# Gather spot, cell numbers and late tails of the first product in a four-layer graph network kernel

### Which function is being tuned?

```python
h = jnp.maximum(_layernorm(x), 0.0)
x = x + segment_sum(take(h * W0, src), dst)          # first product
h = jnp.maximum(_layernorm(x), 0.0)
x = x + sage(h, edge_index, ...)                     # two products, 64 -> 128 -> 64
h = jnp.maximum(_layernorm(x), 0.0)
x = x + edge_softmax_layer(h, edge_attr, src, dst)   # segment max, exp, sum
h = jnp.maximum(_layernorm(x), 0.0)
x = x + mean_of_linear(h, ...)                       # fourth product
```

### Which lines change?

The gather of listed rows for the first product is issued before scatter group 20 instead of 8 (`GET_AT`), the additions to `extra` from group 60 instead of 40 (`ADD_AT`). The cell numbers are worked out right after the last step of the sort's codes, ahead of the list arithmetic; they wait for four, later for eight, of ScalarE's copies. `late0` becomes nine steps on VectorE and four on ScalarE (root, square, high cast, middle cast), in a loop in which four batches are under way at a time, with buffers of their own. The square and the two casts run on ScalarE.

```diff
-        GET_AT, ADD_AT = 8, 40
+        GET_AT, ADD_AT = 20, 60
@@ after marks["code"]
+            dve.wait_ge(l_cp, 4)
+            link(V.tensor_scalar(hw, c16[:, 1::2], float(-FIRST), None, ALU.add))
+            link(V.tensor_copy(lw, c16[:, 0::2]))
...
+            link(V.tensor_scalar(hw, row, 8, None, ALU.logical_shift_left))
+            dve.wait_ge(l_cp, 8)
+            link(V.tensor_copy(val[:, :], colT[1]))
+            marks["cell"] = link(V.tensor_tensor(idx[:, :], hw, ll, ALU.bitwise_or))
@@ after the list arithmetic
-            dve.wait_ge(l_cp, 8)
-            link(V.tensor_copy(val[:, :], colT[1]))
...
-            marks["cell"] = link(V.tensor_tensor(idx[:, :], hw, ll, ALU.bitwise_or))
@@ VectorE, late tails
-            def late0(m):
+            def late_sum(m):
                 ext = lists_c[5][m % 2]
                 dve.wait_ge(s_ext[m % 2], ext_due(0, m))
+                marks["late", m] = step(V.tensor_tensor(rows7(xs, m), rows7(xs, m), ext[:, :, 0:F], ALU.add))
                 col = has[:, m * B7:(m + 1) * B7].unsqueeze(2)
-                link(V.tensor_tensor(col, col, ext[:, :, F:XW], ALU.add))
-                marks["ext", 0, m] = link(V.tensor_tensor(rows7(xs, m), rows7(xs, m), ext[:, :, 0:F], ALU.add))
-                norm(rows7(xs, m), hrow[:, :, :])
-                marks["tab", 1, m] = split(hrow[:, :, :], tab[1], m)
+                marks["ext", 0, m] = step(V.tensor_tensor(col, col, ext[:, :, F:XW], ALU.add))
+            def late_var(m):
+                dve.wait_ge(n_sq, m + 1)
+                marks["lvar", m] = step(V.tensor_reduce(n_var[m % 2], n_sqr, AX.X, ALU.add))
+            def late_mean(m):
+                dve.wait_ge(s_prep, max(marks["late", m], marks["lcen", m - 1] if m else 0))
+                marks["lmean", m] = step(V.tensor_reduce(mean7[:, :], rows7(xs, m), AX.X, ALU.add))
+            def late_scale(m):
+                dve.wait_ge(n_root, m + 1)
...
+                marks["lrs", m] = step(V.reciprocal(rs7[:, :], n_sd[m % 2]))
+            def late_rest(m):
+                dve.wait_ge(n_hi, m + 1)
...
+                marks["lrest", m] = step(V.tensor_tensor(n_low[m % 2], n_h[m % 2], rows7(tab[1], m), ALU.subtract))
+            def late_centre(m):
+                dve.wait_ge(s_prep, max(marks["lmean", m], marks["lh", m - 3] if m >= 3 else 0))
+                marks["lcen", m] = step(V.scalar_tensor_tensor(n_cen[m % 3], each(mean7[:, :]), -1.0 / F, rows7(xs, m), ALU.mult, ALU.add))
+            def late_h(m):
...
+                marks["lh", m] = step(V.scalar_tensor_tensor(n_h[m % 2], n_cen[m % 3], 0.0, each(rs7[:, :]), ALU.max, ALU.mult))
+            def late_low(m):
+                dve.wait_ge(n_mid, m + 1)
+                marks["tab", 1, m] = step(V.tensor_tensor(rows7(tab[1], m, 2 * F, F3), n_low[m % 2], rows7(tab[1], m, F, 2 * F), ALU.subtract))
+            def late_all():
+                for i in range(NBAT + 4):
+                    for part, m in ((late_sum, i), (late_var, i - 1), (late_mean, i), (late_scale, i - 2), (late_rest, i - 3),
+                                    (late_centre, i), (late_h, i - 2), (late_low, i - 4)):
+                        if 0 <= m < NBAT:
+                            part(m)
+                dve.wait_ge(s_prep, steps[0])
@@ ScalarE, late tails
-            for m in range(NBAT):
-                root()
-                act.wait_ge(s_prep, marks["tab", 1, m])
-                keep_rows(tab[1], m)
+            for i in range(NBAT + 4):
+                for part, m in ((late_root, i - 1), (late_mid, i - 3), (late_square, i), (late_high, i - 2), (late_keep, i - 4)):
+                    if 0 <= m < NBAT:
+                        part(m)
```

More of the change, by code:

```diff
@@ L174, in gnn_kernel @@
         mean7, var7, sd7, rs7 = [sb(n, [P, B7]) for n in ("mean7", "var7", "sd7", "rs7")]
+        block7 = [batch[:, a * B7 * F:(a + 1) * B7 * F].rearrange("p (t c) -> p t c", t=B7) for a in range(8)]
+        n_cen, n_sqr, n_h, n_low = block7[0:3], block7[3], block7[4:6], block7[6:8]
         def at(a, n, dt=fp32):
@@ L229, in gnn_kernel @@
         veq, vtmp = [a[:, :, :].rearrange("p a c -> p (a c)") for a in part4]
+        n_var, n_sd = [(a[:, :], vtmp[:, b:b + B7]) for a, b in ((var7, 0), (sd7, 8))]
         wk = [at(a * KC * 4, KC * 4) for a in range(7)]
@@ L278, in gnn_kernel @@
         s_var, s_root = sem("s_var"), sem("s_root")
+        n_sq, n_root, n_hi, n_mid = sem("n_sq"), sem("n_root"), sem("n_hi"), sem("n_mid")
         f_le = [sem(f"f_le{h}") for h in range(4)]
@@ L511, in _ @@
             marks["code"] = link(V.tensor_scalar(keyA[:, 1::2], wk[4], basep[:, 0:1], None, ALU.add))
+            dve.wait_ge(l_cp, 4)
+            ints = [a[:, 0:C].bitcast(i32) for a in [wk[5]] + fb[1:] + fa[0:3]]
+            hw, lw, ht, hl, lt, ll, row = ints
+            sum_ = fa[3][:, 0:C]
+            c16 = colT[0].bitcast(i16)
+            link(V.tensor_scalar(hw, c16[:, 1::2], float(-FIRST), None, ALU.add))
+            link(V.tensor_copy(lw, c16[:, 0::2]))
+            link(V.tensor_scalar(ht, hw, 8, None, ALU.arith_shift_right))
+            link(V.tensor_scalar(hl, hw, P - 1, 1, ALU.bitwise_and, ALU.logical_shift_left))
+            link(V.tensor_scalar(lt, lw, 7, None, ALU.arith_shift_right))
+            link(V.tensor_scalar(ll, lw, P - 1, None, ALU.bitwise_and))
+            link(V.scalar_tensor_tensor(sum_, ll, float(T), lt, ALU.mult, ALU.add))
+            link(V.scalar_tensor_tensor(row, ht, float(P * T), sum_, ALU.mult, ALU.add))
+            link(V.tensor_scalar(lw, hw, 7, 1, ALU.arith_shift_right, ALU.bitwise_and))
+            link(V.tensor_tensor(ll, hl, lw, ALU.bitwise_or))
+            link(V.tensor_scalar(hw, row, 8, None, ALU.logical_shift_left))
+            dve.wait_ge(l_cp, 8)
+            link(V.tensor_copy(val[:, :], colT[1]))
+            marks["cell"] = link(V.tensor_tensor(idx[:, :], hw, ll, ALU.bitwise_or))
             def segments(a):
@@ L535, in _ @@
             link(V.tensor_tensor(first[:, 0:1], first[:, 0:1], basep[:, 1:2], ALU.add))
-            dve.wait_ge(l_cp, 8)
-            ints = [a[:, 0:C].bitcast(i32) for a in fb + fa[0:3]]
-            hw, lw, ht, hl, lt, ll, row = ints
-            sum_ = fa[3][:, 0:C]
-            link(V.tensor_copy(val[:, :], colT[1]))
[L542 to L553, removed]
-            marks["cell"] = link(V.tensor_tensor(idx[:, :], hw, ll, ALU.bitwise_or))
             dve.wait_ge(s_din, 16)
@@ L758, in tail0, with step @@
                 link(V.tensor_tensor(rows7(xs, m), rows7(xs, m), aggs[:, m % 2, :, 0:F], ALU.add))
-            def late0(m):
+            def step(ins):
+                steps[0] += 1
+                ins.then_inc(s_prep, 1)
+                return steps[0]
+            def late_sum(m):
                 ext = lists_c[5][m % 2]
                 dve.wait_ge(s_ext[m % 2], ext_due(0, m))
+                marks["late", m] = step(V.tensor_tensor(rows7(xs, m), rows7(xs, m), ext[:, :, 0:F], ALU.add))
@@ L763, in late0 @@
                 col = has[:, m * B7:(m + 1) * B7].unsqueeze(2)
-                link(V.tensor_tensor(col, col, ext[:, :, F:XW], ALU.add))
-                marks["ext", 0, m] = link(V.tensor_tensor(rows7(xs, m), rows7(xs, m), ext[:, :, 0:F], ALU.add))
-                norm(rows7(xs, m), hrow[:, :, :])
-                marks["tab", 1, m] = split(hrow[:, :, :], tab[1], m)
-            dve.wait_ge(s_gate, 64)
+                marks["ext", 0, m] = step(V.tensor_tensor(col, col, ext[:, :, F:XW], ALU.add))
@@ new lines, in late_var @@
+            def late_var(m):
[6 more added lines that the diff above has]
+                dve.wait_ge(n_root, m + 1)
+                if m:
+                    dve.wait_ge(s_prep, marks["lh", m - 1])
+                marks["lrs", m] = step(V.reciprocal(rs7[:, :], n_sd[m % 2]))
@@ new lines, in late_rest @@
+            def late_rest(m):
+                dve.wait_ge(n_hi, m + 1)
+                if m >= 2:
+                    dve.wait_ge(s_prep, marks["tab", 1, m - 2])
+                marks["lrest", m] = step(V.tensor_tensor(n_low[m % 2], n_h[m % 2], rows7(tab[1], m), ALU.subtract))
+            def late_centre(m):
+                dve.wait_ge(s_prep, max(marks["lmean", m], marks["lh", m - 3] if m >= 3 else 0))
+                marks["lcen", m] = step(V.scalar_tensor_tensor(n_cen[m % 3], each(mean7[:, :]), -1.0 / F, rows7(xs, m), ALU.mult, ALU.add))
@@ new lines, in late_h @@
+            def late_h(m):
+                dve.wait_ge(s_prep, max(marks["lrs", m], marks["lrest", m - 2] if m >= 2 else 0))
+                marks["lh", m] = step(V.scalar_tensor_tensor(n_h[m % 2], n_cen[m % 3], 0.0, each(rs7[:, :]), ALU.max, ALU.mult))
[9 more added lines that the diff above has]
+                dve.wait_ge(s_prep, steps[0])
@@ L811, in _ @@
             tail0(NBAT - 1)
-            for m in range(NBAT):
-                late0(m)
+            late_all()
             link(V.tensor_scalar(dinv[:, :], has[:, :], 1.0, None, ALU.max))
```

(19 more changed lines are left out.)

### Where does the old version spend its time?

How to read it: one execution, slowest core, us unless ns; L and a number is a source line. 1 busy time by engine, 2 the same in 40 slices (tenths; PEclk the granted TensorE clock), 3 DMA queues, 4 the chain that set the end, 5 groups by cost and what they waited for, 6 DMA issues and landing times.

```text
span 6792.9 us, 129349 instructions
## 1 busy us (share of the span) xinstructions
PE 5199.7 (77%) x47386; PEld 4664.9 (69%) x47387; DVE 4658.1 (69%) x6434; ACT 3734.0 (55%) x3046; POOL 3315.8 (49%) x3412
## 2 busy tenths in 40 slices
PE   0046558888888726999999999756888888788886
PEld 0012137777777726999999999755777777777776
DVE  9846558888888767888887888634555555555554
ACT  0101137777777625887777787401555455454565
POOL 0467777777777721000000000277777777777730
PEclk9988779999999968999999999877999999899998
DMA  9988987777777636666676666434777777676785
GB/s 350 353 244 262 285 281 237 238 232 239 241 239 235 186 95 170 193 198 193 193 195 181 194 200 195 134 82 107 157 153 160 152 154 151 144 157 147 159 140 112
DMA packets 1691090, 1314.15 MB, mean 193 GB/s; under 512 B 920211, under 2 KB 1555092, under 8 KB 1690032
## 3 DMA queue, kind: packets, MB, share of 16 engines
q1 hardware_dynamic: 872085, 948.47, 47.3%
q10 hardware_dynamic: 705808, 299.82, 18.6%
q0 software_dynamic: 112592, 57.76, 5.2%
HBM read 833.36 MB, written 311.54 MB: 169 GB/s over the span
## 4 chain that ended last, share of the span: by engine, by line
PE 41%; DVE 7%; ACT 5%; issue 4%; DMA 3%; POOL 3%; DVEq 1%; SPq 0%; ACTq 0%; POOLq 0%
PE pair L1653 22%; PE pair L1773 8%; PE wide L1797 6%; ACT u L1547 3%; POOL u L1154 3%; ACT batch L1547 1%; DMA extra<-hi_b,tsel 1%; PE wide L1836 1%; DMA u<-zrows,stage 1%; DVE u L921 1%; DMA u<-cells 1%; DVEq L417 1%; DVE batch L986 1%; DVE u L618 0%; ACT u L1404 0%
## 5 line engine op out<-in xcount | busy, mean ns | idle before, releaser
L1653 PE MATMUL pair<-tab,u 128*128 128x192 bf16 (+1 forms) x29106 | 2537.7, 247 | 186.7 <-ACT u L1404 181.1
L1653 PEld LDWEIGHTS pair<-tab,u 128*128 128x128 bf16 x29106 | 2467.5, 98 | 208.4 <-ACT u L1404 184.1
L1404 ACT ACTIVATE u<-u 128x1792 bf16<-128x1792 uint8 (+1 forms) x1360 | 2272.3, 1701 | 434.6 <-PE pair L1653 211.9
L1154 POOL DMA_INDIRECT u<-zrows,stage x1664 | 1611.7, 969 | 1315.7 <-DMA zrows<-batch 783.2
L1119 POOL DMA_INDIRECT cells<-val,idx x1664 | 1614.0, 970 | 754.4 <-issue 490.7
L618 DVE TENSOR_REDUCE u<-u 128x1792 bf16<-128x1792 uint8 (+1 forms) x838 | 1673.7, 2020 | 396.0 <-PE pair L1653 258.5
L1773 PE MATMUL pair<-u 128*128 x4880 | 941.8, 351 | 399.0 <-DVE u L921 380.7
L1773 PEld LDWEIGHTS pair<-u 128*128 128x128 f32 x4880 | 858.4, 204 | 474.7 <-issue 473.2
L1547 ACT ACTIVATE u<-u 128x1792 bf16<-128x1792 uint8 x317 | 524.7, 1684 | 309.6 <-PE wide L1797 303.0
L1613 PE MATMUL wide<-u,wbd 128*128 128x512 f32 x840 | 511.1, 700 | 193.1 <-DMA u<-in_ea 97.6
L1797 PE MATMUL wide<-u 128*128 128x193 bf16 x5544 | 521.5, 246 | 36.3 <-ACT u L1547 30.0
(11 more groups left out here) (270 smaller groups left out, 4374.7 us busy)
## 6 DMA issues: line engine op xcount, KB each, us to landing
u<-cells SPq DMA_DIRECT2D x2100, 224.0 KB, 3.1
cells<-zt SPq DMA_DIRECT2D x100, 1568.0 KB, 15.7
u<-in_ea SPq DMA_DIRECT2D x420, 256.0 KB
ex_d<-u ACTq DMA_DIRECT2D x420, 256.0 KB
u<-ex_d SPq DMA_DIRECT2D x208, 512.0 KB
u<-gate_d SPq DMA_DIRECT2D x420, 64.1 KB
u<-gate_d ACTq DMA_DIRECT2D x420, 64.0 KB
cells<-val,idx POOLq DMA_INDIRECT x1664
```

The source lines that it names most:

```text
L1154: pool.indirect_dma_start(out=ring3[:, slot, k, :], out_offset=None, in_=zrows, in_offset=bass.IndirectOffsetOnAxis(ap=stage[:, st, c:c + ...
L1404: return S.activation(to, of, ACT.Copy)
L1653: mm = M(acc(p, t // 2 * 2 + b)[:, 0:width], ring[:, q % nr, (b * CK + k) * P:(b * CK + k + 1) * P], table[:, j, 0:width], start=j == 0 an ...
```

### How long did it take before?

| what | us |
|---|---|
| DVE: last step ahead of list arithmetic and cell numbers ends (L511) | 214.95 |
| DVE: list arithmetic (L517 to L535), then cell numbers (L541 to L554) | about 19.5, then 17 |
| ACT: eight copies of edge columns (L1344), from and to | 217.4 to 223.4 |
| POOL: first scatter starts | 252.1 |
| scatters in 250 to 300, in 300 to 350, in 2300 to 2430 us | 28, 37, 104 |
| store of `trow` is issued; the gather that waits for it starts | 312.7; 383.2 |
| DVE: last step of the backward scan (L755) starts | 2338.7 |
| DVE idle before casts (L618) for loads of `cells`, from 2300 us on, the four longest | 7.1, 12.8, 24.8, 23.9 |
| late tails, first to last | 2470.8 to 2573.6 |
| TensorE busy between 2470 and 2574 us, granted clock there | 0.00, 0.50 |

### What happened to the run time?

The edit saved 1.1% of the run time.

The changed kernel took 6717.32 us, the median of four runs (6711.77 to 6719.82), beside 6793.59 us for the kernel before. The ratio is 0.9887, with a 95% interval of 0.987 to 0.9904. A second set of runs, on another occasion, gave 0.9887 again (0.9872 to 0.9902). The prediction was 6725 us.

What follows compares the result with a forecast made beforehand. The prediction took GpSimd's scatters, then fourteen late tails alone on VectorE, to bound the kernel up to the first product's end. It summed 6794.8 - 42 - 29 = 6724 us and predicted 6725 us, between 6709 and 6748.

Steps and rivals of the forecast that it cites:

- The scatters bound the first product: Up to the end of the first product, GpSimd's scatters, the last at 2428.3 us, are the bound and stay it.
- the 60 us: Some 60 us of load waits around and behind the backward scan's last steps, more than the 42 us won.
- 42 us from the scatters: GpSimd's scatters before the first product's end: 32.3 us of standing go, and 10 us come from an earlier start.
- The other 10 us: Gain counted at the end of the scatters from starting about 14 us earlier, since the first scatters are slow.
- The 14 us: Earlier scatter start: cell numbers move ahead of about 20 us of list arithmetic, less some 5.5 us of waiting.
- VectorE's wait for ScalarE's copies: At the moved cell numbers, VectorE waits some 5.5 us for ScalarE's copies.
- 29 us from the tails: Fourteen late tails alone on VectorE, with TensorE idle: 74 us against 103 us, so 29 us less.
- the time of one batch: In the late tails on VectorE: seven operations of 0.62 us, two small ones and gaps, about 5.0 us, from 7.34 us.
- 5.0 and 74 us forecast: Late tails: about 5.0 us a batch; fourteen batches and some 4 us to fill and drain are 74 us.
- All that was won reaches the end: Behind the late tails: the 42 us and 29 us are both taken whole off the kernel's 6794.8 us.
- a warning that loads or stores of the next product might collide: After the first product: less gain may arrive if loads or row stores of the next product collide; no size given.

### Why the prediction of the time was right, though two of its terms were not

The main cause of the measured 76 us is that two stretches in which TensorE stood became shorter. The last scatter of edge counts, for which the first product waits, came 39 us earlier, mostly because GpSimd no longer stands 32.3 us for a table store in the middle of its scatters. The normalization of 14 batches between the first and second product took 56.4 us instead of 103.8 us. Of these 87 us, 10 us were given back in the last layer of the profiled execution.

- **The scatters bound the first product: right.** With the gather of listed rows moved alone, the kernel took 33 us less. With a quarter of the scatters left out on top of the whole change, the first product ended another 17 us earlier. So the room behind the scatters was about 57 us, near the 60 us that the prediction read from the waits for loads of cells, and enough for all that was won.
- **42 us from the scatters: 39 us measured.** The 32.3 us of standing went entirely. The other 10 us were to come from scatters that start 14 us earlier; they start 11.8 us earlier. The 14 us are 20 us of list arithmetic less 5.5 us of waiting, but the trace of before has 17 us of list arithmetic. With the cell numbers put back in their old place in the changed kernel, the last scatter came 3 to 7 us later. The same move made alone on the kernel before was worth nothing (ratio 0.9999, 0.999 to 1.0008): GpSimd then waited 46.3 us instead of 32.3 us for the same store. The prediction added the two parts as if each stood alone; it held because both were made.
- **VectorE's wait for ScalarE's copies: right.** 5.5 us were foreseen, 5.55 us is what the trace has. The forward scan began 6.3 us later, and nothing of it reached the end of the product.
- **29 us from the tails, as the normalization batches are called: mis-sized, 47 us measured.** The step that failed is the time of one batch: 5.0 us were reckoned from seven operations of 0.62 us with a gap between each, and 3.88 us was measured (from 2460.98 to 2464.86 us). The operations are about as long as before, but no longer wait for the one in front, and then they start 0.49 to 0.54 us apart, before it has ended. With a wait put back behind each step, and all else of the pipeline kept, a batch took 5.05 us and the whole stretch 71.9 us, near the 5.0 and 74 us forecast. So of the 47.4 us, 31.9 us come from three operations fewer and no wait for the root, which is what the prediction had in mind, and 15.5 us from no longer waiting for the step in front. The section "The DRAIN you can't avoid" of the page "VectorE: DVE Perf Modes" in the Trainium skill says both that a semaphore behind each of eight copies costs nothing extra and that an operation that is not held starts earlier. This case's traces agree with the second and not with the first: 0.66 us apart with the waits, 0.49 to 0.54 us without.
- **All that was won reaches the end: not so.** The prediction had everything behind the tails unchanged, but for a warning that loads or stores of the next product might collide. Up to the last layer nothing was lost, and 4 us more were won. The loop over gathered rows in the last layer took 2152.8 us instead of 2143.1 us in the profiled executions. This was no accident of one execution: with the new tails the loop took 2152.8 to 2157.8 us in seven traces, with the old ones 2142.4 to 2147.5 us in four. With the new tails alone the kernel gained 36 us where its tails had gained 47.4 us. One-column fills in VectorE's forward scan, which do nothing else, together with the small tensor they write, brought the loop back to 2142.9 us (42 fills) and 2145.8 us (21). The kernel with 21 fills took 6710.93 us beside 6722.94 us for the changed kernel in the same set. The one with 42, in another set, took 6717.33 us and was not told apart from the changed kernel (ratio 0.9879 beside 0.9887). Copies in the same number on ScalarE, made on the kernel before, left its loop as it was. Why the loop is sensitive is open. The section "Instruction fetch mechanics" of the page "Runtime: NRT & Kernel Launch" in the Trainium skill says that a branch out of the instruction window makes an engine fetch code again; by that, where VectorE's loop lies in memory would matter. No run here shows it: the number of packets that carry instructions does not go with the length of the loop.

The forecast of 6725 us, against 6717 us measured, was thus closer than its terms, and part of that is luck: 18 us too little for the tails, 3 us too much for the scatters, and some 10 to 15 us of loss in the last layer that it didn't have.

### What carries over to other kernels?

When an engine has a long queue of equal work that bounds a stage, look for the one item in it that waits for something else, and put that item where its input is long there; whatever is moved ahead of such an item gains nothing until the item itself is moved. When a chain of dependent VectorE operations stands alone on the path, interleave independent batches and wait only for what is needed: waiting no longer for the step in front gave a third of the gain of that stretch here, at the same operations. After a change, compare the stages that it doesn't touch as well: one with runtime loops lost 10 us here, and its length came back with fills that do no work, for a reason that stays open.

### What did the runs show of the hardware that was not expected?

- VectorE operations on 128x448 float elements of 0.57 to 0.62 us start 0.49 to 0.54 us apart when none waits for the one in front of it, and 0.66 us apart when each does. Fourteen batches of nine steps took 56.4 us and 71.9 us.
- The same loop of indirect gathers, matrix products and VectorE steps takes 2142 to 2148 us or 2153 to 2158 us, and each kernel falls on one side. No line of the loop differed. The 10 us arise between its gathers 625 and 1249, which take 807 to 813 us or 818 to 819 us.
- Scatters on GpSimd are slower early on, while the stores that clear the matrix run (DMA share 1.00): 30 in the 50 us from 250 us on, in the changed kernel, and 40 in the 50 us from 2300 us on (DMA share 0.64). What slows them was not taken apart.
- A store that another engine waits for does not land at a fixed time. In three kernels that leave it and all before it as they were, it was issued at 312.7 to 312.9 us and the gather behind it started at 383.2, 387.6 and 388.4 us, and the last of 1,664 scatters, some 2,050 us later, at 2429.5, 2435.2 and 2436.7 us.
